# One VectorE instruction for the drives of both states of a pair, in a state-space and mixture-of-experts block

## What was changed

Two of the PSUM banks become one tensor of 1024 elements a partition, `y01`; the names `y[0]` and `y[1]` remain views of its halves. `drive` loses its index of the state: one instruction of 128x1024 reads the block's `du` twice through a broadcast, multiplies it by both rows of `Bb` and writes both halves. It waits for both scans of the step before (`2q`) and raises the semaphore by 2. The scans are as they were.

```diff
-        y = [pb(f"y{i}") for i in range(4)]
+        y01 = ctx.enter_context(nc.psum_tensor("y01", [P, 2 * 512], fp32))
+        y = [y01[:, 0:512], y01[:, 512:1024], pb("y2"), pb("y3")]
         fh = [pb(f"fh{i}") for i in range(3)]
         po = pb("po")
         dBu, yT = y[0:2], y[2:4]
...
-            def drive(q, i):
+            def drive(q):
+
                 c, p, g, d, k = place(q)
                 if g == 0:
                     dv.wait_ge(s_du, c * ND + d + 1)
-                if q % 2 == 0 and i == 0:
+                if q % 2 == 0:
                     dv.wait_ge(s_B[k % 3], (k // 3 + 1) * 16)
-                at_least(dv, s_h, 2 * q - 1 + i)
-                dv.tensor_tensor(dBu[i][:, :], du[:, d, :], Bb[k % 3][:, i, :], ALU.mult).then_inc(s_dBu, 1)
+                at_least(dv, s_h, 2 * q)
+                dv.tensor_tensor(y01[:, :].rearrange("p (n t) -> p n t", n=NS),
+                                 du[:, d:d + 1, :].to_broadcast([P, NS, TC]), Bb[k % 3], ALU.mult).then_inc(s_dBu, 2)
...
-                drive(q, 0)
-                drive(q, 1)
+                drive(q)
                 scan(q, 0)
                 scan(q, 1)
```

## The program it belongs to

```
x_dbl = x_conv @ W_x
delta, Bm, Cm = split(x_dbl)
delta = softplus(delta @ W_dt + b_dt)
deltaA = exp(delta * A)                       # decay, per token, channel, state
dBu    = delta * Bm * x_conv                  # drive, per token, channel, state
state_t = deltaA_t * state_(t-1) + dBu_t      # scan over the tokens
y_t     = sum over states of state_t * Cm_t
out     = (y + x_conv * D) * silu(res) @ W_out
```

## Where the time went without the edit

| what | value |
|---|---|
| median of 3 runs | 1609.56 us (1605.83 to 1610.14) |
| profiled execution, its own time | 1609.46 us |
| its span in the profile | 1606.2 us |
| VectorE busy | 1301.2 us (81%) |
| TensorE busy | 1208.8 us (75%) |
| ScalarE busy | 942.0 us (59%) |
| GpSimd busy | 934.7 us (58%) |
| VectorE busy from 700 to 1100 us | 387.94 of 400 us |
| L1256, drives | 342.1 us, 512 instructions |
| L1267, scans | 468.3 + 148.3 us, 512 instructions |

### One profiled run, no edit

The page is one execution under the profiler, slowest core; times in us unless marked ns, Lnnn a source line. Parts: engine busy times, 40 slices in busy tenths (PEclk is TensorE's granted clock), DMA queues, the critical chain, the costliest instruction groups (busy, mean ns, idle before and its releaser), DMA issues.

```text
span 1606.2 us, 20181 instructions
## 1 busy us (share of the span) xinstructions
PE 1208.8 (75%) x5764; PEld 898.9 (56%) x5764; DVE 1301.2 (81%) x1795; ACT 942.0 (59%) x1459; POOL 934.7 (58%) x736
## 2 busy tenths in 40 slices
PE   2796996068788877988897889778888978788730
PEld 1353553036667665766675666657566766667520
DVE  6082221059999999999999999989999999999946
ACT  1310110067787677777777876786777777767500
POOL 0000667616777676777765676766677777667710
PEclk9897998578998988999899899999998999899875
DMA  9999545235465555556555655565555556556478
GB/s 320 300 162 196 203 164 183 92 119 178 171 221 200 193 195 196 174 191 223 193 190 187 208 196 191 191 218 170 194 201 195 186 195 207 186 177 237 160 245 287
DMA packets 142005, 317.04 MB, mean 197 GB/s; under 512 B 14208, under 2 KB 76560, under 8 KB 141776
## 3 DMA queue, kind: packets, MB, share of 16 engines
q1 hardware_dynamic: 99392, 248.36, 46.3%
q10 hardware_dynamic: 30608, 33.89, 8.9%
q0 software_dynamic: 11904, 33.62, 5.7%
HBM read 243.60 MB, written 63.82 MB: 191 GB/s over the span
## 4 chain that ended last, share of the span: by engine, by line
DVE 25%; issue 24%; PE 20%; POOL 13%; another core or an unknown queue 10%; ACT 5%; DMA 3%; DVEq 1%; POOLq 0%; SPq 0%; ACTq 0%
DVE scanbuf L1267 9%; DVE y L1256 8%; POOL scanbuf L1048 7%; POOL slot_inputs L1028 4%; PE y L670 4%; PE fh L631 4%; PE po L614 3%; PE po L576 3%; DVE region L1277 3%; PE po L585 2%; DVE eact L1331 1%; ACT scanbuf L857 1%; DMA xa<-partial_sums 1%; PE y L661 1%
## 5 line engine op out<-in xcount | busy, mean ns | idle before, releaser
L1048 POOL TENSOR_TENSOR scanbuf<-scanbuf,spreadbuf 128x1024 f32<-128x1024 f32 x256 | 602.8, 2355 | 327.7 <-DVE y L1256 315.5
L1267 DVE TENSOR_TENSOR_SCAN scanbuf<-scanbuf,state,y 128x512 f32<-128x512 f32 x384 | 468.3, 1258 | 0.0
L857 ACT ACTIVATE scanbuf<-region,am 128x512 f32<-128x512 f32 x512 | 339.7, 715 | 136.8 <-DVE scanbuf L1267 128.3
L670 PE MATMUL y<-ident,scanbuf 128*128 128x128 f32 x2048 | 288.2, 286 | 111.0 <-POOL scanbuf L1048 109.5
L1256 DVE TENSOR_TENSOR y<-region,spreadbuf 128x512 f32<-128x512 f32 x512 | 342.1, 710 | 0.0
L670 PEld LDWEIGHTS y<-ident,scanbuf 128*128 128x128 f32 x2048 | 243.9, 148 | 164.9 <-POOL scanbuf L1048 152.7
L631 PE MATMUL fh<-xsT,wp 128*128 128x256 f32 x1024 | 249.0, 387 | 0.0
L631 PEld LDWEIGHTS fh<-xsT,wp 128*128 128x128 f32 x1024 | 193.1, 194 | 49.7 <-issue 26.6
L1054 POOL DMA_INDIRECT expert_outputs<-ys,iy x128 | 163.4, 1276 | 21.2 <-issue 17.7
L651 PE MATMUL fh<-wp,eact 128*128 128x256 f32 x512 | 142.9, 429 | 12.5 <-ACT wp L869 11.9
L1267 DVE TENSOR_TENSOR_SCAN scanbuf<-scanbuf,y 128x512 f32<-128x512 f32 x128 | 148.3, 1197 | 0.0
(11 more groups left out here) (135 smaller groups left out, 1550.3 us busy)
## 6 DMA issues: line engine op xcount, KB each, us to landing
spreadbuf<-bc_rows SPq DMA_DIRECT2D x256, 512.0 KB, 4.4
wp<-in_packs SPq DMA_DIRECT2D x64, 514.0 KB, 5.5
xs<-slot_inputs SPq DMA_DIRECT2D x64, 257.0 KB, 2.8
wp<-in_packs SPq DMA_DIRECT2D x64, 257.0 KB, 5.6
region<-expert_outputs ACTq DMA_DIRECT2D x24, 512.0 KB, 6.3
slot_inputs<-zero ACTq DMA_DIRECT2D x1, 11565.0 KB, 83.6
xnT<-xn_transposed SPq DMA_DIRECT2D x16, 512.0 KB, 7.1
partial_sums<-xa SPq DMA_DIRECT2D x16, 512.0 KB, 4.0
```

The costliest lines, as they stand in the source:

```text
L670: mm = pe.matmul(yT[q % 2][:, t * P:(t + 1) * P], hC[q % 3][:, i, t * P:(t + 1) * P], ident[:, :], is_transpose=True, start=False, stop=False,
L857: e = sa.activation(dA[q % DAR][:, i, :], delta[:, d, :], ACT.Exp, scale=am[:, at:at + 1])
L1048: gp.tensor_tensor(hC[q % 3], h[q % 3], Cb[k % 2], ALU.mult).then_inc(s_hC, 1)
L1267: dv.tensor_tensor_scan(h[q % 3][:, i, :], dA[q % DAR][:, i, :], dBu[i][:, :], 0.0 if first else state[:, at:at + 1], ALU.mult, ALU.add).t ...
```

## Timing with the edit

Slower: a run takes 1.0% more time than it did.

The changed kernel takes 1623.83 us (median of 9 runs, 1620.37 to 1632.79) against 1609.56 us before (median of 9 runs, 1605.83 to 1612.74): a ratio of 1.0101, 95% interval 1.008 to 1.0121. It is about 14 us slower. The profiled execution of the changed kernel took 1627.38 us, 3.6 us above the median, so its trace shows a few us more than the median difference. The prediction was 1638 us in a range of 1620 to 1664.

What follows compares the result with a forecast made beforehand. The prediction took VectorE to set the pace in the scan stage, busy 387.94 of 400 us. It summed 1609.6 + 15 + 4 + 20, less some absorption, to near 1640 us and predicted 1638 us, range 1620 to 1664.

Steps and rivals of the forecast that it cites:

- the one that the prediction named first: Drive to scan on VectorE: the scan needs the instruction right ahead, 1.26 us instead of 1.20, 15 us over 256 pairs.
- the saved start-up of one instruction: Merged drive on VectorE: about 1.22 us busy instead of 1.29, saving one start-up of 0.07 us.
- The waits in program order: Scan's up to three more waits behind that for the drive: 0.03 us each, near 0.08 us a pair, 20 us.
- The drive behind a scan with nothing between: Drive waits for the scan of state 1 just ahead: about 40 pairs at 0.07 + 0.04 us each, 4 us.
- That GpSimd finishes inside the scans and gives nothing back: GpSimd in the scan stage: starts at the same signal as before, finishes inside the scans, gives nothing back.
- the absorption: VectorE's small idle times: some of them may absorb a few us of the added cost.
- The direction: Whole kernel: slower by over 0.3%, chance 0.87; faster by over 0.3%, 0.06; within 0.3%, 0.07.

## Afterwards

### Why the prediction was right, and which of its steps were not

The main cause of the 14 us is the one that the prediction named first. With one drive for both states nothing stands between the drive and the scan that reads it, so in all 256 steps the scan starts about 0.035 us after the drive's end instead of 0.083 us before it. That is 0.118 us lost in each step, 30 us, of which the saved start-up of one instruction gives back half: from drive to scan it is 1.263 us in the median instead of 1.204, 15.1 us in all. The prediction had 1.26 against 1.20 and 15 us. The cost of the waits was shown alone: two drives as before, but with the waits that the merged one needs, took 1616.5 us against 1605.7 us, and the start of the scan moved from 1.204 to 1.329 us behind that of the drives. And it could in part be taken away: with the merged drive kept and a piece of other work put between drive and scan in 136 of the 256 steps, the kernel took 1596.2 us. Of this gain of about 27 us some 16 are these gaps, by 136 x 0.118 us; the traces show the rest as drives stretched less and as less idle time of VectorE, and no kernel with two drives was run in the same order, so how much of it the order alone gives stays open.

The Trainium skill, VectorE: DVE Perf Modes, "The DRAIN you can't avoid", says that a chain of eight copies took 13.88 us with a semaphore behind each and also 13.88 us with one behind the last only, so that the semaphore costs nothing extra there. Taken as a rule for the drives and scans here, it would make the waits alone free and leave the merge its saved start-up. This trace does not agree: an instruction that waits for its predecessor starts 0.035 us behind its end, one that does not 0.083 us before it, and the waits alone cost 10.8 us.

**The waits in program order: 20 us predicted, nothing measured.** The prediction counted up to three more waits of the scan behind the wait for the drive, at 0.03 us each. From the end of the drive to the start of the scan it is 34 to 37 ns in all 256 steps, the same whatever the number of waits. In the instruction records the late wait, for the drive, sits on the scan itself; the others, already fulfilled, are separate sequencer instructions that run while the drive is still working. Here is the one with two such waits, ahead of 384 of the 512 scans in the changed kernel (ns):

```profile
L1269 DVEq EVENT_SEMAPHORE  x384: 49/50/50, 496.6 to 1541.6; - x192
```

The Trainium skill, Perfetto Trace Analysis, "Identifying Dependency Chains", says that an instruction which waits for several engines may have such instructions put in front of it; the trace agrees. What the prediction took as the price of one more wait, a gap of 0.15 instead of 0.04 us in the routing, came from a separate sequencer instruction that carried the late wait itself and a semaphore increment, so it was not the price of a wait already fulfilled.

**The drive behind a scan with nothing between: 4 us predicted, 7.9 measured.** This is the drive's own wait for the scan of state 1 just ahead of it, and here the late wait does sit on a separate instruction. Timeline of VectorE, before and then in the changed kernel:

```profile
837.13 1.25 DVE L1267 TENSOR_TENSOR_SCAN scanbuf<-scanbuf,state,y 128x512 f32<-128x512 f32 x1
838.30 1.42 DVE L1256 TENSOR_TENSOR y<-region,spreadbuf 128x512 f32<-128x512 f32 x2
```

```profile
845.48 2.45 DVE L1270 TENSOR_TENSOR_SCAN scanbuf<-scanbuf,state,y 128x512 f32<-128x512 f32 x2
848.06 1.23 DVE L1258 TENSOR_TENSOR y<-region,spreadbuf 128x1024 f32<-128x1024 f32 x1
```

The scans end at 847.93 and the drive starts at 848.06. It is 0.133 us in 21 of these 39 steps and 0.104 in the other 18, where it was 0.076 us of overlap before; the prediction took 0.04 us, from rows where the wait sat on the follower. With two drives and the same waits, 18 of the 39 drives carried the wait themselves and started 0.035 us behind the scan, the other 21 had it on a separate instruction and started at 0.104 us.

**That GpSimd finishes inside the scans and gives nothing back was wrong in both directions.** It took something: its product and its scatters and the instructions of VectorE that read two tensors from SBUF are in each other's way. Timeline of both engines in the changed kernel:

```profile
896.15 1.23 DVE L1258 TENSOR_TENSOR y<-region,spreadbuf 128x1024 f32<-128x1024 f32 x1
896.20 2.05 POOL L1055 DMA_INDIRECT expert_outputs<-ys,iy  x1 [0.15 <-issue]
897.41 2.45 DVE L1270 TENSOR_TENSOR_SCAN scanbuf<-scanbuf,state,y 128x512 f32<-128x512 f32 x2
898.27 2.38 POOL L1049 TENSOR_TENSOR scanbuf<-scanbuf,spreadbuf 128x1024 f32<-128x1024 f32 x1
899.97 1.78 DVE L1258 TENSOR_TENSOR y<-region,spreadbuf 128x1024 f32<-128x1024 f32 x1
```

A scatter that starts beside a drive of 1.23 us takes 2.05 us (1.27 was the median before). The product behind it starts at 898.27 instead of some 0.15 us behind the drive, ends at 900.65, and the next drive, begun at 899.97, takes 1.78 us: 0.68 us until the product ends and then 1.10. All 41 drives that began over 0.1 us before a running product's end ended 1.10 us behind that end. The 18 scatters that ran beside at least 1.15 us of a drive took 2.03 to 2.07 us, and the 9 that met no drive at most 1.01. Longer scatters go with late products: 36 products started over 0.3 us behind the drive before, 49 in the changed kernel, 2 without scatters. And the stretch of the drives, what they take beyond their median, grew by 8.4 us. Without scatters (the experts' rows written from ScalarE's queue to fixed places) the stretch was gone, and the merged kernel was 8 us behind the one with two drives (1598.2 against 1590.1) instead of 14, a difference that is uncertain by several us. The Trainium skill, SBUF — State Buffer, "SBUF: two separate sides", says that GpSimd and a VectorE instruction with two SBUF inputs take a shared pair of ports as an exclusive lock for a whole instruction; the trace agrees, with the 0.68 us above.

It also gave something back, and that is the absorption which the prediction only guessed at. Before, the product ended 0.17 us behind the second scan, in the median, and held up the piece of work that follows; in the changed kernel the scans end later and it is 0.04 us. The smallest of these pieces shows it. Timelines of both engines, first before, then after; the scans end at 809.23 and 817.26, the product at 809.40 and 817.30, the piece 0.02 us behind the product:

```profile
806.79 2.44 DVE L1267 TENSOR_TENSOR_SCAN scanbuf<-scanbuf,state,y 128x512 f32<-128x512 f32 x2
807.05 2.35 POOL L1048 TENSOR_TENSOR scanbuf<-scanbuf,spreadbuf 128x1024 f32<-128x1024 f32 x1 [1.96 <-DVE y L1256]
809.16 0.26 DVE L1324 TENSOR_TENSOR iy<-xs,rows_of 128x2 uint32<-128x2 f32 x1
```

```profile
814.81 2.45 DVE L1270 TENSOR_TENSOR_SCAN scanbuf<-scanbuf,state,y 128x512 f32<-128x512 f32 x2
814.94 2.36 POOL L1049 TENSOR_TENSOR scanbuf<-scanbuf,spreadbuf 128x1024 f32<-128x1024 f32 x1 [2.03 <-DVE y L1258]
817.17 0.15 DVE L1327 TENSOR_TENSOR iy<-xs,rows_of 128x2 uint32<-128x2 f32 x1
```

All 64 of them, as minimum, median and maximum in ns, before and after:

```profile
L1324 DVE TENSOR_TENSOR iy<-xs,rows_of x64: 148/268/405, 366.0 to 1523.4; 128x2 uint32<-128x2 f32 x64
```

```profile
L1327 DVE TENSOR_TENSOR iy<-xs,rows_of x64: 134/147/268, 366.2 to 1543.9; 128x2 uint32<-128x2 f32 x64
```

The median went from 0.268 to 0.147 us, just what the scan was late. All such pieces together fell from 258.4 to 252.5 us, and the idle times of VectorE above 0.15 us from 29.2 to 20.8 us, probably since TensorE had more time, which no run tests alone. These two make 14.3 us; less some 2 us that the scans and small gaps took more, they are the 12.4 us that the steps with other work between scan and drive got back.

The sum in the two profiled executions: 15.1 from drive to scan, 7.9 behind scans with nothing between, 8.4 of stretch, 1.6 in the scans, less 12.4, is 20.6 of the 20.8 us by which the scan stage grew; the medians differ by 14.3. The predicted 1638 us was 14 us too high. Its terms, less the absorption, made 28.4 us where the trace shows 20.6: the 20 us for waits that cost nothing were in part made up by the 3.9 us more behind the scans and by the 8.4 us of stretch, which it had at nothing. The other 6 us are the distance between the profiled executions and the medians. The direction held because the first term was right. That the time fell into the range, 4 us above its lower end of 1620 us, was in part luck, as an error on either side offset the other.

### What to carry to other kernels

Before two instructions of a saturated engine are merged, see what their order hides: here the second of two independent instructions stood between the first and its reader, and merged they left the reader to wait in the open, 0.118 us a step against 0.059 us saved. A merged instruction wants a piece of other work, whose inputs are ready, between itself and its reader: with a piece done later than it used to be the kernel took 1596 us, with a piece done earlier, which met inputs that weren't ready, 1648 us. And a longer instruction of VectorE that reads two SBUF tensors can hold up GpSimd for longer: the longest scatter took 2.07 us instead of 1.47, and late products then stretched the drives by 8.4 us more.

### What the runs showed of the hardware that was not expected

- Waits that are already fulfilled cost nothing behind a late one when the late one sits on the instruction itself: 0.035 us from the end of the drive to the start of the scan. Where the late one is a separate sequencer instruction it was 0.104 us, and 0.133 us where that instruction carried a second wait.
- A scatter issue of GpSimd took at most 1.54 us beside drives of 0.69 us (1.47 in the kernel before, 1.54 with both waits) and up to 2.07 us beside drives of 1.23 us. With a piece of other work between drives and scans it took up to 2.73 us (two drives, piece done early) and 3.27 us (merged, piece done late).
- An instruction of two elements a partition took 0.268 us in the median before and 0.147 us in the changed kernel; in both it mostly began while GpSimd's product ran, and ended some 0.02 us behind it.
